# An attention-and-experts layer on eight cores: a root for each half of the tokens, a ones tile for the warm-up, one load for the first weights, and the third round's queries projected ahead of the first score

## Chip, cores and metric

The kernel runs on all 8 cores of one Trainium2 chip, four to a die. Each core works on one of eight sequences and there is no traffic between the cores. The metric is the device time in microseconds of the slowest core.

## What is computed

Each core computes one pre-norm transformer layer on 512 tokens of width 128:

```python
x = x + attention(layernorm(x))     # 16 heads of 64, one shared key/value head, rope, causal softmax, Wo
x = x + experts(layernorm(x))       # top 2 of 8 experts: a common SwiGLU (512 wide) with rank-16 updates per expert
```

with `layernorm(x) = (x - mean) / sqrt(var + 1e-5)`. All is in float32. Keys and values are one head of 64 each, so every query head attends to the same keys.

## The kernel before

The kernel is written for each engine as its own list of instructions, in a fixed order, with semaphores between the engines. Every engine works through its list in that order, so an instruction that waits holds up all behind it on its engine.

**Tiles.** The 512 tokens are four tiles of 128, in two halves of two tiles. The 16 heads are taken four at a time, in four couples. A round is one half with one couple, so there are eight rounds (`ROUNDS`); each has four steps (`s` = 0 to 3: two tiles times two pairs of heads), 32 steps in all, numbered `n`.

**The front.** SyncE (SP) loads half of x, the key/value weights `wkv`, the first couple's query weights, half 1's rope table, the last two couples' query weights, and then all later weights. ScalarE's own queue loads the other half of x, half 0's rope table and the second couple's query weights. TensorE waits for GpSimd's identity, then runs `WARM_UP` = 8 products of it that nobody reads. VectorE computes for each half the statistics (L411), variances (L418) and the centred tokens (L429); only then it adds epsilon for all four tiles (`guard_variances`, L423). GpSimd raises the four columns to the power -1/2 in one instruction (`roots`, L307), and VectorE refines that with one Newton step (`refine_roots` and `scales`, L453, L455, L445, L447). The reciprocal deviation isn't applied to the tokens but to the rope table (`scale_table`, L438) and to the values (`copy_values`, L838).

TensorE meanwhile turns the centred tokens (L1003), ScalarE copies them (L820), and TensorE projects keys and values (`project_keys`, L1018) and the first queries (`project_queries`, L1010). VectorE multiplies the keys by the scaled table (L511, L515) and then the queries (`scale_queries`, L476 and L477). The sum of their two products is built half by VectorE (`rotate_first_half`, L503; rounds 0 and 1) and otherwise by GpSimd (`rotate`, L316 and L317). TensorE transposes the rotated queries (`transpose_queries`, L1041); ScalarE rounds them (`high_queries`, L848 and L849; L854 and L855 for round 0) and VectorE takes the remainder (`split_queries`, L494 and L496; L484 and L487 for round 0). Rounded part and remainder go into the score products as two halves of a float32.

**A step.** TensorE multiplies queries and keys (`score`, L1059 and L1061). VectorE adds the mask and finds each row's maximum (`row_max`, L536). ScalarE takes exponents and row sums (`exponents`, L864). TensorE turns the probabilities (`turn_probs`, L1073), ScalarE copies them (`copy_turned`, L873), and TensorE multiplies by the values (`mix_values`, L1089).

**Between rounds.** VectorE inverts the row sums (L546) and, at the first step of the next round, transposes the inverses (`flip_inverse`, L552). SP writes them to DRAM with four transfers (L272), waits for these, and reads them back spread over 64 partitions each with two (L277) into `inv_wide`. Two rounds later than the probabilities, and ahead of that round's first row maximum, VectorE multiplies the mixed values by them (`scale_heads`, L568), and TensorE projects the heads with Wo (L1099).

**The order around the change.** In VectorE's list, at the first step of round r (1 to 6), `scale_queries(r + 1)` stands behind the flip, and at the third step `split_queries(r + 1)`. In TensorE's list, `project_queries(r + 1)` stands behind the first score of round r and `transpose_queries(r + 1)` behind the third. Round 1's queries are a case of their own: projected in the front, copied by ScalarE (`copy_late_queries`) and scaled by GpSimd (`scale_late_queries`). Half 1's keys are copied by ScalarE as well (`copy_late_keys`) and rotated by GpSimd (`rotate_late_keys`). The expert part follows the eight rounds.

Of the kernel before, what the change touches and what calls it, by code (L numbers as in the profile page):

```python
# [29 lines left out]
P = 128  # L30
S, D = 512, 128
NT = S // P
# [25 lines left out]
WARM_UP = 8  # L58
# [31 lines left out]
def layer(nc, x_dram, wkv_dram, wq_dram, wo_dram, gate_dram, down_drams, rope_dram, inv_dram, out_dram):  # L90
    with ExitStack() as ctx:
# [6 lines left out]

        ident = sb("ident", [P, P])
# [4 lines left out]
        wq = sb("wq", [P, H * DH])  # L104
        wkv = sb("wkv", [P, 3 * DH])
# [85 lines left out]
        projected = [psum[:, 1 if r == 1 else 6, :] for r in range(ROUNDS)]  # L191
# [29 lines left out]
        wq_loaded = [sem(f"wq_loaded{k}") for k in range(3)]  # L221
        wkv_loaded, wo_loaded, gate_loaded = (sem(n) for n in ("wkv_loaded", "wo_loaded", "gate_loaded"))
        expert_loaded = {n: sem(n + "_loaded") for n in names}
        w_high, w_split = sem("w_high"), sem("w_split")
        ident_ready, order_ready, power_ready = sem("ident_ready"), sem("order_ready"), sem("power_ready")
        mask_ready = sem("mask_ready")
# [29 lines left out]
        def _(sp):  # L256
            sp.dma_start(x[:, 0:2, :], x_dram[0:2 * P, :].rearrange("(i p) d -> p i d", p=P)).then_inc(x_loaded[0], 16)

            sp.dma_start(wkv[:, :], wkv_dram).then_inc(wkv_loaded, 16)
            sp.dma_start(wq[:, 0:4 * DH], wq_dram[:, 0:4 * DH]).then_inc(wq_loaded[0], 16)  # L260
            sp.dma_start(rope[:, 1, :, :, :], rope_dram[:, 1, :, :, :]).then_inc(rope_loaded[1], 16)
            sp.dma_start(wq[:, 8 * DH:], wq_dram[:, 8 * DH:]).then_inc(wq_loaded[2], 16)
# [24 lines left out]
        def _(pool):  # L287
# [66 lines left out]
            roots(0, slice(0, NT), 1)  # L354
# [4 lines left out]
            for r in range(1, ROUNDS):  # L359
# [5 lines left out]
                if r == COUPLES + 1:  # L365
                    roots(1, tiles(0), 2)
# [19 lines left out]
            roots(1, tiles(1), 3)  # L386
# [4 lines left out]
        def _(dve):  # L391
# [40 lines left out]
            def scale_table(a):  # L432

                dve.wait_ge(rope_loaded[a], 16)
                dve.wait_ge(rstd_ready, 1)
# [277 lines left out]
            rotate_first_half(0)  # L713
            scale_table(1)
# [3 lines left out]
            for n in range(STEPS):  # L718
# [25 lines left out]
                if r == COUPLES + 1 and s == 3:  # L744
                    refine_roots(1, tiles(0), 2)
# [30 lines left out]
            refine_roots(1, tiles(1), 3)  # L776
# [35 lines left out]
        def _(act):  # L812
# [17 lines left out]
            def copy_values(a):  # L830

                act.wait_ge(kv_in_psum, a + 1)
                act.wait_ge(rstd_ready, 1)
# [99 lines left out]
            act.dma_start(wq[:, 4 * DH:8 * DH], wq_dram[:, 4 * DH:8 * DH]).then_inc(wq_loaded[1], 16)  # L933
# [4 lines left out]
            copy_late_queries()  # L938
            for l in range(HT):
                high_first_queries(l)  # L940
            copy_late_keys()
            copy_values(0)
            copy_values(1)
            for n in range(STEPS):
# [3 lines left out]
                if n == 2 or (s == 2 and 1 <= r < ROUNDS - 1):  # L948
# [3 lines left out]
                exponents(n)  # L952
                if s < 2 and n >= 2:
# [45 lines left out]
        def _(pe):  # L999
# [6 lines left out]
            def project_queries(r):  # L1006
                a, c = divmod(r, COUPLES)
                for l in range(HT):
                    i = HT * a + l
                    last = nc.tensor.matmul(projected[r][:, l * 2 * P:(l + 1) * 2 * P], xnT[:, i * P:(i + 1) * P],  # L1010
                                            wq[:, c * 2 * P:(c + 1) * 2 * P], start=True, stop=True)
                last.then_inc(q_in_psum, 1)

            def project_keys(a):
                pe.wait_ge(xnT_ready, a + 1)
                for l in range(HT):
                    i = HT * a + l
                    last = nc.tensor.matmul(kv_ps[a][:, l, :, :].rearrange("p m d -> p (m d)"),  # L1018
                                            xnT[:, i * P:(i + 1) * P], wkv[:, :], start=True, stop=True)
                last.then_inc(kv_in_psum, 1)  # L1020

            def turn_keys(a):
                pe.wait_ge(k_rows_ready, a + 1)
                if a == 1:

                    pe.wait_ge(v_ready, 1)
# [5 lines left out]
            def transpose_queries(r):  # L1032
# [3 lines left out]
                if r == 1:  # L1036
                    pe.wait_ge(q_ready, 2)
# [374 lines left out]
```

## Time and profile before

| | |
|---|---|
| median of 3 runs | 139.25 us (139.09 to 139.76) |
| the profiled execution's own time | 139.06 us |
| its span (slowest core) | 137.2 us |
| spans of cores 0 to 7 | 135.6, 136.6, 137.1, 137.2, 134.5, 136.1, 135.5, 137.2 us |
| busy share of the span, core 7 | TensorE 91%, VectorE 71%, ScalarE 64%, GpSimd 28% |

The span is the time from a core's first instruction to its last; what lies around it belongs to starting and ending the program. The page of the profile shows the slowest core, here core 7, and the other cores were read from the same execution.

### The profile page before, as it was taken

What the parts mean: (1) busy time and instruction counts of PE and PEld (TensorE: products, weight loads), DVE (VectorE), ACT (ScalarE), POOL (GpSimd) and SP (SyncE); (2) the same over time, 40 slices, a digit from 0 to 9 for tenths busy, and PEclk for the clock granted to TensorE, in tenths of its full rate; (3) what the DMA queues carried; (4) which work ended last, traced back from release to release, by engine and by line L of the source; (5) the groups of instructions that cost most, each with busy time, mean ns of one, the idle gap of its engine ahead of it and who ended that gap; (6) DMA issues with size and microseconds to landing.
All of it is one profiled execution on the core that took longest, in us unless ns stands there. A gap on an engine that the chain in (4) does not pass through costs nothing.

```text
span 137.2 us, 2799 instructions; the slowest of 8 cores (134.5 to 137.2 us)
## 1 busy us (share of the span) xinstructions
PE 124.4 (91%) x892; PEld 105.5 (77%) x892; DVE 97.7 (71%) x361; ACT 88.5 (64%) x241; POOL 37.9 (28%) x64
## 2 busy tenths in 40 slices
PE   5856779696998999999999999999999999999992
PEld 5635668575796877897798789779789998999881
DVE  0768879559696987969896668865337897369923
ACT  3214997867878889999778789689614771079010
POOL 5026901504118063062209900000542000640000
PEclk9999689999999999999999999999999999999999
DMA  3699300020201102002001100200110000000001
GB/s 108 189 306 296 105 2 5 23 56 1 76 5 45 32 4 76 5 1 76 2 1 41 43 0 1 79 5 1 40 37 5 0 0 0 0 0 5 19 22 41
DMA packets 9343, 6.02 MB, mean 44 GB/s; under 512 B 1264, under 2 KB 8432, under 8 KB 9328
## 3 DMA queue, kind: packets, MB, share of 16 engines
q1 hardware_dynamic: 8768, 5.45, 13.4%
q10 hardware_dynamic: 560, 0.39, 1.1%
q8 instruction: 7, 0.11, 0.4%
q14 instruction: 8, 0.07, 0.2%
HBM read 5.54 MB, written 0.29 MB: 43 GB/s over the span
## 4 chain that ended last, share of the span: by engine, by line
PE 65%; DVE 12%; DMA 10%; issue 4%; SPq 3%; POOL 3%; ACT 2%; DVEq 0%; ACTq 0%; POOLq 0%
PE psum L1089 12%; PE psum L1073 10%; PE psum L1130 7%; PE psum L1132 7%; PE psum L1131 7%; PE psum L1059 6%; DMA inv_wide<-inverses 5%; PE psum L1061 5%; PE psum L1099 3%; DVE probs L536 3%; PE psum L1041 2%; DMA x<-in_x 2%; DMA inverses<-inv_turned 2%; SPq L272 2%; ACT probs L864 2%
## 5 line engine op out<-in xcount | busy, mean ns | idle before, releaser
L864 ACT ACTIVATE probs<-probs,neg_max 128x128 f32<-128x128 f32 (+3 forms) x64 | 35.3, 555 | 7.3 <-DVE neg_max L536 7.2
L536 DVE CUSTOM_DVE_ANT_0 probs<-psum,mask 128x128 f32<-128x128 f32 (+3 forms) x64 | 28.7, 487 | 9.5 <-PE psum L1061 9.2
L1059 PE MATMUL psum<-k_hi,q_split 128*128 128x256 f32 (+2 forms) x64 | 23.6, 378 | 2.4 <-DVE q_split L487 1.4
L873 ACT ACTIVATE probs_T<-psum 128x256 f32<-128x256 f32 (+3 forms) x32 | 22.2, 694 | 4.3 <-PE psum L1073 4.0
L1073 PE MATMUL psum<-ident,probs 128*128 128x128 f32 x160 | 23.0, 275 | 0.4 <-ACT probs_T L873 0.3
L1089 PE MATMUL psum<-probs_T,v 128*64 128x256 f32 (+1 forms) x192 | 20.6, 352 | 0.0
L1061 PE MATMUL psum<-k_lo,q_split 128*128 128x256 f32 (+2 forms) x64 | 20.5, 331 | 0.0
L1073 PEld LDWEIGHTS psum<-ident,probs 128*128 128x128 f32 x160 | 18.7, 142 | 2.3 <-issue 1.1
L1089 PEld LDWEIGHTS psum<-probs_T,v 128*64 128x64 f32 x192 | 12.4, 136 | 7.1 <-issue 2.0
L1059 PEld LDWEIGHTS psum<-k_hi,q_split 128*128 128x128 f32 x64 | 12.6, 197 | 5.3 <-issue 3.7
L316 POOL TENSOR_TENSOR q_rot<-q_cos,q_sin 128x256 f32<-128x256 f32 x6 | 4.4, 727 | 36.2 <-DVE q_sin L477 36.2
L1061 PEld LDWEIGHTS psum<-k_lo,q_split 128*128 128x128 f32 x64 | 12.7, 198 | 0.4
L864 ACT ACTIVATION_READ_ACCUMULATOR probs<-probs,neg_max 128x1 f32 x64 | 12.2, 191 | 0.0
L381 POOL TENSOR_TENSOR zm_hi<-mask_T,z_hi 128x256 fp32r<-128x256 f32 x4 | 2.9, 732 | 30.9 <-DVE zm_lo L655 30.9
L910 ACT ACTIVATE gated<-psum 128x256 f32<-128x256 f32 x16 | 6.0, 384 | 7.0 <-PE psum L1132 6.7
L568 DVE TENSOR_TENSOR heads_T<-psum,inv_wide 128x512 f32<-128x512 f32 x8 | 5.5, 691 | 6.7 <-DMA inv_wide<-inverses 5.1
L663 DVE TENSOR_TENSOR hidden<-gated,psum 128x256 f32<-128x256 f32 x16 | 6.6, 418 | 3.1 <-ACT gated L910 3.1
L1041 PE MATMUL psum<-ident,q_rot 128*128 128x128 f32 x32 | 5.6, 301 | 3.5 <-POOL q_rot L317 3.3
L1010 PE MATMUL psum<-wq,xnT 128*128 128x256 f32 x32 | 8.3, 382 | 0.3 <-DMA wq<-in_wq 0.3
L1099 PE MATMUL psum<-wo,heads_T 128*128 128x128 f32 x64 | 8.5, 276 | 0.0
L1099 PEld LDWEIGHTS psum<-wo,heads_T 128*128 128x128 f32 x64 | 8.0, 191 | 0.1
L1041 PEld LDWEIGHTS psum<-ident,q_rot 128*128 128x128 f32 x32 | 3.8, 150 | 5.3 <-POOL q_rot L317 4.5
(167 smaller groups left out, 266.7 us busy)
## 6 DMA issues: line engine op xcount, KB each, us to landing
inv_wide<-inverses SPq DMA_DIRECT2D x16, 128.0 KB, 3.1
wo<-in_wo SPq DMA_DIRECT2D x1, 512.0 KB, 9.7
inverses<-inv_turned SPq DMA_DIRECT2D x32, 1.0 KB
wq<-in_wq SPq DMA_DIRECT2D x1, 256.0 KB, 5.8
w_gate<-in_w_gate SPq DMA_DIRECT2D x1, 256.0 KB, 8.1
w_up<-in_w_up SPq DMA_DIRECT2D x1, 256.0 KB, 8.3
b_gate<-in_b_gate SPq DMA_DIRECT2D x1, 256.0 KB, 8.5
b_up<-in_b_up SPq DMA_DIRECT2D x1, 256.0 KB, 8.2
```

The lines of the kernel that those rows point to most:

```text
L536: nc.vector.tensor_tensor_reduce(out=probs[s][:, h, 0:(i + 1) * P], in0=scores(n)[:, h, 0:(i + 1) * P], in1=mask[:, S - (i + 1) * P:], sca ...
L864: nc.scalar.activation(at, at, ACT.Exp, bias=neg_max[:, s, h:h + 1], scale=-1.0, accum_out=row_sum[:, s, h:h + 1]).then_inc(exp_done, 1)
L873: nc.scalar.activation(probs_T[r % 2][:, 2 * p:2 * p + 2, 0:i + 1, l * P:(l + 1) * P], turned(m).rearrange("p h (j q) -> p h j q", q=P), A ...
L1041: last = nc.tensor.transpose(out, q_rot[:, 2 * s:2 * s + 2, :].rearrange("p h d -> p (h d)"), ident[:, :])
L1059: nc.tensor.matmul(out, q, k_hi[:, 0:seen_keys(i)], start=h == 0 or not together, stop=False, skip_group_check=True)
L1061: last = nc.tensor.matmul(out, q, k_lo[:, 0:seen_keys(i)], start=False, stop=h == 1 or not together, skip_group_check=True)
L1073: last = nc.tensor.transpose(turned(m)[:, h, j * P:(j + 1) * P], probs[s][:, h, j * P:(j + 1) * P], ident[:, :])
L1089: last = nc.tensor.matmul(mixed[h * DH:(h + 1) * DH, p * HS + lo:(p + 1) * HS], v[:, j, :], probs_T[r % 2][:, 2 * p + h, j, lo:HS], start= ...
L1099: last = nc.tensor.matmul(mixed[:, l * P:(l + 1) * P], heads_T[:, (p * HT + l) * P:(p * HT + l + 1) * P], wo[:, 2 * (r % COUPLES) + p, :], ...
L1130: nc.tensor.matmul(out, w_hi[n][:, at], hi, start=start, stop=False, **more)
L1131: nc.tensor.matmul(out, w_hi[n][:, at], lo, start=False, stop=False, **more)
L1132: return nc.tensor.matmul(out, w_lo[n][:, at], hi, start=False, stop=stop, **more)
```

## The change

It has four parts.

- **A root for each half.** `guard_variances` and GpSimd's `roots` run once for each half instead of once for all four tiles. Half 0's refinement follows half 1's centring as before; half 1's refinement and scales move behind `rotate_first_half(0)`. `rstd_ready` counts to 2, and what belongs to half 1 waits for 2.
- **Warm-up.** TensorE's warm-up products read a tile of ones that VectorE clears to 1.0 as its first instruction, and there are 9 of them. The identity is waited for behind them.
- **Joined first weights.** `wkv` and the first couple's query weights come in one load of 224 KB, laid out side by side in DRAM.
- **Round 2's queries.** TensorE projects them behind `transpose_queries(0)`, ahead of the first score, into the bank that held half 1's keys; therefore it waits there for the late keys' copy, for the first `v_ready` and for the last query weights. VectorE scales them at step 1 instead of step 4. They are transposed, rounded and split at step 5 instead of step 6. ScalarE copies the late keys and half 1's values ahead of rounding the first queries, and half 0's values behind it.

```diff
-WARM_UP = 8
+WARM_UP = 9
...
-        wq = sb("wq", [P, H * DH])
-        wkv = sb("wkv", [P, 3 * DH])
+        first_w = sb("first_w", [P, 7 * DH])
+        wkv = first_w[:, 0:3 * DH]
+        late_wq = sb("late_wq", [P, (H - 4) * DH])
+        wq = [first_w[:, 3 * DH:] if c == 0 else late_wq[:, (c - 1) * 2 * P:c * 2 * P] for c in range(COUPLES)]
...
-        projected = [psum[:, 1 if r == 1 else 6, :] for r in range(ROUNDS)]
+        projected = [psum[:, {1: 1, 2: 7}.get(r, 6), :] for r in range(ROUNDS)]
...
 # SP
-            sp.dma_start(wkv[:, :], wkv_dram).then_inc(wkv_loaded, 16)
-            sp.dma_start(wq[:, 0:4 * DH], wq_dram[:, 0:4 * DH]).then_inc(wq_loaded[0], 16)
+            sp.dma_start(first_w[:, :], first_w_dram).then_inc(first_w_loaded, 16)
...
 # GpSimd
-            roots(0, slice(0, NT), 1)
+            for a in range(HALVES):
+                roots(0, tiles(a), a + 1)
...
 # VectorE
-                dve.wait_ge(rstd_ready, 1)
+                dve.wait_ge(rstd_ready, a + 1)
...
+            nc.vector.memset(warm[:, :], 1.0).then_inc(warm_ready, 1)
             for k in range(2):
                 nc.vector.memset(row_inv[k][:, :], 1.0).then_inc(inv_cleared, 1)
             for a in range(HALVES):
                 row_stats(0, tiles(a))
                 variances(0, tiles(a))
+                guard_variances(0, tiles(a))
                 centre(tiles(a))
-            guard_variances(0, slice(0, NT))
-            refine_roots(0, slice(0, NT), 1)
-            scales(0, slice(0, NT)).then_inc(rstd_ready, 1)
+            refine_roots(0, tiles(0), 1)
+            scales(0, tiles(0)).then_inc(rstd_ready, 1)
             scale_table(0)
             rotate_keys()
             scale_queries(0)
             rotate_first_half(0)
+            refine_roots(0, tiles(1), 2)
+            scales(0, tiles(1)).then_inc(rstd_ready, 1)
             scale_table(1)
...
-                if s == 0 and 1 <= r < ROUNDS - 1:
+                if n == 1:
+                    scale_queries(2)
+                if s == 0 and 2 <= r < ROUNDS - 1:
                     scale_queries(r + 1)
...
-                if s == 2 and 1 <= r < ROUNDS - 1:
+                if n == ROUND_STEPS + 1 or s == 2 and 2 <= r < ROUNDS - 1:
                     split_queries(r + 1)
...
 # ScalarE
             copy_late_queries()
+            copy_late_keys()
+            copy_values(1)
             for l in range(HT):
                 high_first_queries(l)
-            copy_late_keys()
             copy_values(0)
-            copy_values(1)
...
-                if n == 2 or (s == 2 and 1 <= r < ROUNDS - 1):
+                if n == 2 or (s == 2 and 2 <= r < ROUNDS - 1):
                     high_queries(r + 1)
                 if s >= 2:
                     copy_turned(n - 2)
                 exponents(n)
+                if n == ROUND_STEPS + 1:
+                    high_queries(2)
...
 # TensorE
+            def fill(count):
+                for _ in range(count):
+                    nc.tensor.matmul(psum[:, 0, 0:P], warm[:, :], warm[:, :], start=True, stop=True)
+
+            pe.wait_ge(warm_ready, 1)
+            fill(WARM_UP)
             pe.wait_ge(ident_ready, 2)
-            for _ in range(WARM_UP):
-                nc.tensor.matmul(psum[:, 0, 0:P], ident[:, :], ident[:, :], start=True, stop=True)
             turn_tokens(0)
-            pe.wait_ge(wkv_loaded, 16)
+            pe.wait_ge(first_w_loaded, 16)
             project_keys(0)
-            pe.wait_ge(wq_loaded[0], 16)
             project_queries(0)
...
             transpose_queries(0)
+            pe.wait_ge(late_k_copied, 1)
+            pe.wait_ge(v_ready, 1)
+            pe.wait_ge(wq_loaded[1], 16)
+            project_queries(2)
             pe.wait_ge(k_ready, 1)
             pe.wait_ge(q_ready, 1)
...
-                if s == 0 and 1 <= r < ROUNDS - 1:
+                if s == 0 and 2 <= r < ROUNDS - 1:
                     project_queries(r + 1)
...
-                if s == 2 and 1 <= r < ROUNDS - 1:
+                if n == ROUND_STEPS + 1 or s == 2 and 2 <= r < ROUNDS - 1:
                     transpose_queries(r + 1)
```

## Rows read from the trace of the kernel before

**Rows 1.** The table of the cores: span, mean granted clock of TensorE.
```profile
core 1: 136.6 us, clock 1.000
...
core 4: 134.5 us, clock 1.000
...
core 7: 137.2 us, clock 0.988
```
**Rows 2.** Timeline of core 4: start, length, engine, line, operation [idle before, releaser].
```profile
47.95 0.66 PE L1041 MATMUL psum<-ident,q_rot 128*128 128x128 f32 x4
```
**Rows 3.** Chain of waits of core 7: start, length, what.
```profile
26.04 4.05 DMA inv_wide<-inverses
...
34.88 3.17 DMA inv_wide<-inverses
```
**Rows 4.** Timeline of core 7, from the start to the first score.
```profile
1.41 3.67 PE L1240 MATMUL psum<-ident 128*128 128x128 f32 x16 [1.41 <-POOL ident L292]
...
3.95 0.49 DVE L411 BATCH_NORM_STATS2 stats<-x 128x6 f32<-128x128 f32 x2 [2.96 <-DMA x<-in_x]
...
6.19 0.89 PE L1018 MATMUL psum<-wkv,xnT 128*128 128x192 f32 x4 [0.56 <-ACT xnT L820]
...
7.40 1.13 PE L1010 MATMUL psum<-wq,xnT 128*128 128x256 f32 x4 [0.33 <-DMA wq<-in_wq]
...
7.74 0.16 DVE L453 TENSOR_TENSOR norm_tmp<-norm_tmp 128x4 f32<-128x4 f32 x1 [1.23 <-POOL norm_tmp L307]
...
9.12 0.42 DVE L511 TENSOR_TENSOR k_scaled_by<-psum,rope 128x256 f32<-128x256 f32 x1
...
9.93 0.68 DVE L476 TENSOR_TENSOR q_cos<-psum,rope 128x512 f32<-128x512 f32 x1
...
14.41 0.35 PE L1059 MATMUL psum<-k_hi,q_split 128*128 128x256 f32 x1 [1.45 <-DVE q_split L487]
```
**Rows 5.** The power's line on core 7: duration in ns, least, median, most.
```profile
L307 POOL TENSOR_TENSOR norm_tmp<-norm_tmp,minus_half x3: 716/747/1037, 6.7 to 104.9; 128x2 f32<-128x2 f32 x2, 128x4 f32<-128x4 f32 x1
```
**Rows 6.** DMA issues of core 7: count, KB each, us from issue to landing.
```profile
rope<-in_rope ACTq DMA_DIRECT2D x1, 128.0 KB, 4.2
wq<-in_wq SPq DMA_DIRECT2D x1, 128.0 KB, 5.6
```
**Rows 7.** Timeline of core 1, front and round 1.
```profile
6.22 1.62 PE L1018 MATMUL psum<-wkv,xnT 128*128 128x192 f32 x4 [0.56 <-ACT xnT L820]
...
8.04 2.08 PE L1010 MATMUL psum<-wq,xnT 128*128 128x256 f32 x4 [0.20 <-DMA wq<-in_wq]
...
10.22 0.69 DVE L476 TENSOR_TENSOR q_cos<-psum,rope 128x512 f32<-128x512 f32 x1 [0.34 <-PE psum L1010]
...
17.58 0.42 DVE L536 CUSTOM_DVE_ANT_0 probs<-psum,mask 128x256 f32<-128x256 f32 x1 [0.48 <-PE psum L1061]
...
21.67 0.17 DVE L546 RECIPROCAL row_inv<-row_sum 128x2 f32<-128x2 f32 x1 [0.20 <-ACT probs L864]
21.87 0.21 DVE L552 STREAM_TRANSPOSE inv_turned<-row_inv 128x32 f32<-128x32 f32 x1
...
29.55 0.69 DVE L568 TENSOR_TENSOR heads_T<-psum,inv_wide 128x512 f32<-128x512 f32 x1 [1.15 <-DMA inv_wide<-inverses]
```
**Rows 8.** Timeline of core 7, round 1 to round 4.
```profile
18.09 0.42 DVE L536 CUSTOM_DVE_ANT_0 probs<-psum,mask 128x256 f32<-128x256 f32 x1 [1.32 <-PE psum L1061]
...
22.19 0.21 DVE L552 STREAM_TRANSPOSE inv_turned<-row_inv 128x32 f32<-128x32 f32 x1
...
22.33 0.66 DVE L476 TENSOR_TENSOR q_cos<-psum,rope 128x512 f32<-128x512 f32 x1
...
22.91 0.68 DVE L477 TENSOR_TENSOR q_sin<-psum,rope 128x512 f32<-128x512 f32 x1
...
30.11 0.69 DVE L568 TENSOR_TENSOR heads_T<-psum,inv_wide 128x512 f32<-128x512 f32 x1 [1.40 <-DMA inv_wide<-inverses]
...
50.67 0.66 PE L1041 MATMUL psum<-ident,q_rot 128*128 128x128 f32 x4
```

More of the change, by code:

```diff
@@ L96, in sem @@
             return ctx.enter_context(nc.semaphore(name))
+        warm = sb("warm", [P, P])
         ident = sb("ident", [P, P])
@@ L220, in layer @@
         rope_scaled, rstd_ready = sem("rope_scaled"), sem("rstd_ready")
-        wq_loaded = [sem(f"wq_loaded{k}") for k in range(3)]
-        wkv_loaded, wo_loaded, gate_loaded = (sem(n) for n in ("wkv_loaded", "wo_loaded", "gate_loaded"))
+        wq_loaded = [sem(f"wq_loaded{k}") for k in range(2)]
+        first_w_loaded, wo_loaded, gate_loaded = (sem(n) for n in ("first_w_loaded", "wo_loaded", "gate_loaded"))
         expert_loaded = {n: sem(n + "_loaded") for n in names}
@@ L225, in layer @@
         ident_ready, order_ready, power_ready = sem("ident_ready"), sem("order_ready"), sem("power_ready")
+        warm_ready = sem("warm_ready")
         mask_ready = sem("mask_ready")
@@ L365, in _ @@
                 if r == COUPLES + 1:
-                    roots(1, tiles(0), 2)
+                    roots(1, tiles(0), 3)
             def second_mask(a):
@@ L385, in _ @@
             second_mask(0)
-            roots(1, tiles(1), 3)
+            roots(1, tiles(1), 4)
             mask_inputs(1)
@@ L744, in _ @@
                 if r == COUPLES + 1 and s == 3:
-                    refine_roots(1, tiles(0), 2)
+                    refine_roots(1, tiles(0), 3)
                     normalise(tiles(0))
@@ L775, in _ @@
             hide(0, 2)
-            refine_roots(1, tiles(1), 3)
+            refine_roots(1, tiles(1), 4)
             hide(0, 3)
@@ L832, in copy_values @@
                 act.wait_ge(kv_in_psum, a + 1)
-                act.wait_ge(rstd_ready, 1)
+                act.wait_ge(rstd_ready, a + 1)
                 if a == 0:
@@ L1010, in project_queries @@
                     last = nc.tensor.matmul(projected[r][:, l * 2 * P:(l + 1) * 2 * P], xnT[:, i * P:(i + 1) * P],
-                                            wq[:, c * 2 * P:(c + 1) * 2 * P], start=True, stop=True)
+                                            wq[c], start=True, stop=True)
                 last.then_inc(q_in_psum, 1)
@@ L1018, in project_keys @@
                     last = nc.tensor.matmul(kv_ps[a][:, l, :, :].rearrange("p m d -> p (m d)"),
-                                            xnT[:, i * P:(i + 1) * P], wkv[:, :], start=True, stop=True)
+                                            xnT[:, i * P:(i + 1) * P], wkv, start=True, stop=True)
                 last.then_inc(kv_in_psum, 1)
@@ L1024, in turn_keys @@
                 if a == 1:
-                    pe.wait_ge(v_ready, 1)
+                    pe.wait_ge(v_ready, 2)
                 for l in range(HT):
@@ L1033, in transpose_queries @@
                 pe.wait_ge(q_rotated, r + 3 if r > 0 else 2)
-                if r == 1:
-                    pe.wait_ge(q_ready, 2)
+                if 1 <= r <= 2:
+                    pe.wait_ge(q_ready, r + 1)
                 for s in range(ROUND_STEPS):
@@ L1247, in _ @@
             turn_keys(0)
-            pe.wait_ge(wq_loaded[1], 16)
+            pe.wait_ge(wq_loaded[0], 16)
             project_queries(1)
@@ L1267, in _ @@
                     turn_keys(1)
-                if r == 1 and s == 0:
-                    pe.wait_ge(wq_loaded[2], 16)
-                if s == 0 and 1 <= r < ROUNDS - 1:
+                if s == 0 and 2 <= r < ROUNDS - 1:
                     project_queries(r + 1)
@@ L1281, in _ @@
                     pe.wait_ge(wo_loaded, 16)
-                    pe.wait_ge(late_k_copied, 1)
+                    pe.wait_ge(q_scaled, 3)
                     pe.wait_ge(v_ready, 2)
@@ L1382 @@
     attention = {
-        "wkv": np.concatenate([wk, wk_rot, wkv[:, DH:]], axis=1), "wq": wq, "wo": wo, "gate_w": gate_w.T,
+        "first_w": np.concatenate([wk, wk_rot, wkv[:, DH:], wq[:, :4 * DH]], axis=1), "late_wq": wq[:, 4 * DH:],
+        "wo": wo, "gate_w": gate_w.T,
     }
```

6 lines of the change are left out of this document (3 added, 3 removed).

## The prediction

> **What bounds the kernel now.** I read the table of the cores first: spans from 134.5 to 137.2 us, and the program ends with its slowest core [rows 1]. Then I looked for the point from which all cores take the same time. It is the transposition of the sixth round's queries: from there core 4 needs 134.5 - 47.95 = 86.5 us, core 7 needs 137.2 - 50.67 = 86.5 [rows 1, 2, 8]. So the 2.7 us between the cores arise before 51 us, and so must any gain: every edit of this change lies in the first 23 us, and what follows is handed on whole.
>
> The timeline of core 7 shows the front as one queue on VectorE: it waits for x until 3.95, works almost without a gap, waits 1.23 us for GpSimd's power (L453), scales the rope table, rotates the keys (9.12) and scales the first queries (9.93); TensorE's first score starts at 14.41 after waiting 1.45 us for VectorE's split [rows 4]. The chain of waits then runs through VectorE to the turned inverses of round 0, and from there over a round trip through DRAM, whose second half took 4.05 us the first time and 3.17 the next [rows 3]. VectorE stands 1.40 us at 30.11 waiting for it on core 7, and 1.15 on core 1, with the row maxima of round 2 queued behind [rows 7, 8]. From the flip of the inverses to that point are 30.11 - 22.19 = 7.92 us on core 7 and 29.55 - 21.87 = 7.68 on core 1. Hence round 1 is priced by one event: when that flip is issued. Work taken out of round 1 after the flip only lengthens the wait.
>
> **A root for each half.** The power of half 0 is now issued before half 1's statistics and centring. These are the same as half 0's, and the pair of centrings alone is the kind of work that stands between L411 and L453; the two statistics take 0.49 [rows 4]. The power itself shrinks from 1037 ns on 128x4 to about 747 on 128x2 [rows 5], so the 1.23 falls to about 0.94, and half 1's statistics, variance and centring (over 1 us by the same rows) cover that. What is left is one more guard on VectorE, like L453's 0.16. Gain: 1.23 - 0.16 = 1.07; keys could be rotated at 8.05 instead of 9.12, queries scaled at 8.86 instead of 9.93. Bounds: 0.94 is exposed if the cover fails (gain 0.13), and 1.23 at best.
>
> The second half's refinement, four operations of 0.16 or 0.64 us and their gaps, now stands after the first half's rotation. The cover is the path of the queries meanwhile over GpSimd, TensorE and ScalarE, for which VectorE waits before it splits; I take nothing, and 0.64 if the cover is gone. ScalarE's late values wait for this refinement, and the rounding of the first queries is queued behind them, so a late refinement would reach the score too: the same 0.64, not a second one.
>
> **Joined first weights.** The keys' projection now needs 224 KB instead of 96. Bounds by core 7's rows: not before the rope table of ScalarE's queue, of the same issue time, 1.31 + 4.2 = 5.5; not after today's first query weights, 1.79 + 5.6 = 7.4 [rows 6]. I take the middle, 6.45, because the joined load ends half a load earlier if rows of both queues are served in turn. The Trainium skill says so too: "DMA: Bandwidth & Descriptors", section "Queues, rings and completion order", has each DMA engine take turns between the queues packet by packet, so a load's place in its queue counts as well as its bytes; by that rule alone the joined load would land next to the rope table, at about 5.5, and the sum for half-clock cores below would improve by 0.2. No row here shows the turns themselves.
>
> At full speed the keys' and queries' projections take 0.89 and 1.13 [rows 4]: 6.45 + 2.02 = 8.47, before the 8.86 that VectorE wants. Nothing lost on core 7; at 7.4 the end is 9.42 and half the gain is gone. On core 1 the same matmuls take 1.62 and 2.08 [rows 7], so TensorE ran there at the lower of its two levels (1.2 against 2.4 GHz), though the mean granted clock of core 1 reads 1.000 [rows 1]; I go by the durations. From 6.45 the pair ends at 10.15; today it ends at 8.04 + 2.08 = 10.12, and VectorE already waits 0.34 for it. On such a core the root gains nothing: TensorE has become the front's bound. At the early bound it starts at 6.22 as today and ends at 9.92 (gain 0.2), at the late one, core 1's own 8.04, at 11.74 (loss 1.6).
>
> **Warm-up.** Sixteen instructions took 3.67 us from 1.41 [rows 4]; the ones tile frees them from GpSimd's identity and adds two, 0.46 at the same rate. VectorE's extra memset lies in its 2.96 us wait for x. TensorE so stops about when it does today, 5.1, and then idles until the joined load. Core 1 came out of today's warm-up at half speed and core 7 did not [rows 4, 7]; an earlier start speaks for more cores rising in time, the longer idle against it. I take no change in how many cores start slow. The Trainium skill, "TensorE: Matmul & The Clock Gate", section "What's actually happening", calls the throttled state the default, lifted by activity; that fits core 1's rows and is what the first rival below builds on.
>
> **Round 2's queries ahead.** The projection (four matmuls, 1.13 as at L1010) goes into TensorE's 1.45 us wait before the first score: nothing at full speed, 2.08 - 1.45 = 0.63 at half [rows 4, 7]. Its new waits (late keys copied, late values ready, the late weights) hold the first score back too; all of them end before that score by the order on ScalarE, or cost the 0.64 above. The scaling on VectorE moves from behind the flip to ahead of the third row maximum. It takes from 22.33 to 22.91 + 0.68 = 23.59, or 1.26 us [rows 8]. Before, it lay in the shadow of the round trip; now it lies ahead of the flip that starts the trip. What hides it is VectorE's idle time there: on core 1 0.48 + 0.20 = 0.68 [rows 7], so 0.58 is added to the flip; on core 7, whose mean granted clock is 0.988, that is 3.4 us at half, 1.32 [rows 1, 8], so nothing. Bounds 0 and 1.26; I take 0.58 for a core at full speed. The stall of TensorE for round 2's rotation goes, as GpSimd is done long before, but it lay inside the round trip: worth nothing.
>
> **The sum.** Core 7: -1.07 + 0 to the flip, 137.2 becomes 136.1. Core 1: 0 + 0.58, 136.6 becomes 137.2. The slowest core changes its name and keeps its time. With the load a little early on some slow core (0 to -0.2), the span is 137.0 to 137.2 against 137.2; the profiled execution took 139.06 us, 1.9 more than its span, so 138.9 to 139.1, beside a median of 139.25. I say 138.9. About 0.5% (0.7 us) is what a measurement can tell from no change.
>
> **Rivals.** *All cores start fast.* The earlier and longer warm-up raises every core before the projections; by the skill's page above, activity is what lifts the clock, and that would do it. Then core 1 gets -1.07 + 0.58 and core 7 -1.07: slowest span 136.1, time 138.0. For it: core 7's rows; against it: core 1 had 3.7 us of matmuls and stayed slow. 0.22. *The round trip is shorter.* Its 4.05 us are 0.88 over the next one's 3.17 [rows 3]; if that excess belongs to something that the new order no longer meets, every core that waits for the trip gains up to 0.88: 138.9 - 0.9 = 138.0, or 137.2 with the first rival. 0.15. *Slower: the joined load arrives late on a core at half clock.* At core 7's 7.4 the pair ends at 7.4 + 3.70 = 11.1, a loss of 1.0 on core 1, and 0.58 on top: 138.2, time 140.0; at 8.04, 140.6. It decides from a landing at about 7.2 on such a core. For it: today core 1's query weights came at 8.04. Against it: these are half a load behind the joined one. 0.20. *The forecast*, that TensorE and the moved scaling take what the root gives: 0.43, with 138.4 to 139.6 as its own range.
>
> Faster by over 0.5% takes the first two rivals, 0.37; within, 0.43; slower, 0.20. For the range I leave out 137.2 at the lower end and the 140.6 at the upper: 137.6 to 140.2.
>
> **What would show it.** Right: L453 no longer waits for the power; VectorE waits instead for TensorE's first projections on some core with matmuls of 2 us; the third row maximum stands directly behind the moved scaling; VectorE's wait for the inverses grows on most cores, and the distance from flip to scaled heads stays 7 to 8 us where it waits. Wrong: if that distance is near 6.5 everywhere, or if no core shows half-speed projections, the time falls by a microsecond; if the keys' projection begins after 7.2 with half-speed matmuls, it rises.

## The result, and the profile after

The changed kernel takes 142.56 us in the median (142.12 to 144.91, 4 runs) against 139.5 us for the kernel before on the same chip; the ratio is 1.021, 95% interval 1.0153 to 1.0267. The profiled execution took 142.12 us. The forecast was 138.9 us, with a range of 137.6 to 140.2. Here and below a median is over all executions and a ratio over those in the undisturbed state alone, which is why the two can differ, most of all for pool_later, where five of twelve executions count as undisturbed.

The table of the cores, as in [rows 1]: span and mean granted clock.

```profile
core 1: 138.3 us, clock 0.975
...
core 3: 140.3 us, clock 0.987
core 4: 138.8 us, clock 0.975
...
core 7: 140.0 us, clock 0.975
```

Every core is longer, cores 1 and 4 by 1.7 and 4.3 us [rows 1], so no single late core explains it. The timeline of core 7 answers to [rows 4] and [rows 8] (start, length, engine, line, operation, [idle before, releaser]; between the rows shown some of other engines are left out). On VectorE L417 is the statistics, L459, L461, L451 and L453 are the refinement, L444 scales the table, L482 the queries, L509 rotates half of them, L490 and L493 split them, L558 is the flip, L574 scales the heads. On GpSimd L312 is the power, L322 a rotation, L335 and L336 scale the late queries. On TensorE L1031 projects keys and values, L1023 queries, L1072 is the score, L1054 transposes queries; ScalarE's L849 copies the values.

```profile
3.62 0.49 DVE L417 BATCH_NORM_STATS2 stats<-x 128x6 f32<-128x128 f32 x2 [2.49 <-DMA x<-in_x]
...
6.00 0.79 POOL L312 TENSOR_TENSOR norm_tmp<-norm_tmp,minus_half 128x2 f32<-128x2 f32 x1 [0.45 <-DVE norm_tmp L429]
6.15 0.15 DVE L459 TENSOR_TENSOR norm_tmp<-norm_tmp 128x2 f32<-128x2 f32 x1
6.33 0.16 DVE L461 TENSOR_TENSOR norm_tmp<-norm_tmp 128x2 f32<-128x2 f32 x1
6.53 0.17 DVE L451 TENSOR_SCALAR norm_tmp<-norm_tmp 128x2 f32<-128x2 f32 x1
...
6.89 1.65 PE L1031 MATMUL psum<-first_w,xnT 128*128 128x192 f32 x4 [1.16 <-DMA first_w<-in_first_w]
...
10.31 0.69 DVE L482 TENSOR_TENSOR q_cos<-psum,rope 128x512 f32<-128x512 f32 x1 [0.77 <-PE psum L1023]
...
11.63 0.43 DVE L509 TENSOR_TENSOR q_rot<-q_cos,q_sin 128x256 f32<-128x256 f32 x1
11.68 0.96 POOL L322 TENSOR_TENSOR q_rot<-q_cos,q_sin 128x256 f32<-128x256 f32 x1 [4.89 <-DVE q_sin L483]
11.97 0.68 DVE L459 TENSOR_TENSOR norm_tmp<-norm_tmp 128x2 f32<-128x2 f32 x1
12.69 0.16 DVE L461 TENSOR_TENSOR norm_tmp<-norm_tmp 128x2 f32<-128x2 f32 x1
12.81 1.26 POOL L335 TENSOR_TENSOR q_cos<-heads_T,rope 128x512 f32<-128x512 f32 x1 [0.17 <-POOL q_rot L322]
12.88 1.21 DVE L451 TENSOR_SCALAR norm_tmp<-norm_tmp 128x2 f32<-128x2 f32 x1
14.03 1.26 POOL L336 TENSOR_TENSOR q_sin<-heads_T,rope 128x512 f32<-128x512 f32 x1
14.13 1.18 DVE L453 TENSOR_TENSOR rstd<-norm_tmp 128x2 f32<-128x2 f32 x1
15.40 0.52 ACT L849 ACTIVATE v<-psum,rstd 128x64 f32<-128x64 f32 x2 [2.83 <-DVE rstd L453]
...
16.02 1.25 PE L1023 MATMUL psum<-late_wq,xnT 128*128 128x256 f32 x4 [2.68 <-issue]
...
17.73 0.55 PE L1072 MATMUL psum<-k_hi,q_split 128*128 128x256 f32 x1 [0.46 <-DVE q_split L493]
...
26.04 0.21 DVE L558 STREAM_TRANSPOSE inv_turned<-row_inv 128x32 f32<-128x32 f32 x1
...
32.65 0.69 DVE L574 TENSOR_TENSOR heads_T<-psum,inv_wide 128x512 f32<-128x512 f32 x1 [0.72 <-DMA inv_wide<-inverses]
...
53.08 0.66 PE L1054 MATMUL psum<-ident,q_rot 128*128 128x128 f32 x4
```

What the reader is to see stands between 11.97 and 15.31. The four operations of the second half's refinement have the same size as those of the first half at 6.15, but take 0.68, 0.16, 1.21 and 1.18 us in place of 0.15 to 0.17, and 3.34 in all with their gaps. The long ones end with GpSimd's: 12.88 + 1.21 = 14.09 beside 12.81 + 1.26 = 14.07, and 14.13 + 1.18 = 15.31 beside 14.03 + 1.26 = 15.29. ScalarE's late values wait 2.83 us for the last of them, and TensorE stands 2.68 us.

The path of core 7 from mark to mark, from these rows and [rows 1, 4, 8], each line being a difference of two starts:

| core 7, us | before | after | change |
|---|---|---|---|
| start to x | 3.95 | 3.62 | -0.33 |
| x to scaling of the first queries | 5.98 | 6.69 | +0.71 |
| to the first score | 4.48 | 7.42 | +2.94 |
| to the flip | 7.78 | 8.31 | +0.53 |
| to the scaled heads | 7.92 | 6.61 | -1.31 |
| to the sixth round's transposition | 20.56 | 20.43 | -0.13 |
| to the end of the span | 86.5 | 86.9 | +0.4 |

The sum is 2.8 us, from 137.2 to 140.0. The line of 2.94 is common to seven cores: on them the first score follows the queries' scaling by 7.41 to 7.44 us, where seven cores of before have 4.48 to 4.50; on core 3, the slowest, it is 5.94 (see below). The table of windows for core 7 shows what TensorE's pause does next (stretch, its length, busy time and instructions of TensorE's matmuls, its weight loads, VectorE, ScalarE and GpSimd, then TensorE's granted clock, DMA share and GB/s).

```profile
14.00:16.00 2.00, 0.00 (x0) 0.01 (x1) 1.86 (x3) 0.60 (x3) 1.92 (x3) 1.00 0.51 172
16.00:18.00 2.00, 1.52 (x5) 0.97 (x6) 1.92 (x6) 1.84 (x6) 1.54 (x3) 0.71 0.03 6
18.00:20.00 2.00, 1.91 (x9) 1.62 (x9) 1.49 (x8) 0.70 (x4) 0.00 (x0) 0.50 0.00 0
```

TensorE (first busy column) did nothing from 14 to 16, and its granted clock then falls to 0.50, which is 1.2 GHz, in the middle of the first scores. The other cores show the same link: on all seven cores with a pause of 2.67 or 2.68 us the clock falls, within it or soon behind it, to 0.50 to 0.56 in a stretch of 2 us; on core 3, whose pause is 0.49 us, it reads 1.00 from 14 to 24 us, and a matmul of the first score takes 0.28 us in place of core 7's 0.41.

### The profile page after: what moved, and what is told of

Read it like the earlier page. It is cut to its first block, busy times and chain, and to the rows that moved or that the text cites. A ratio compares the mean times of both kernels' runs of the same rounds, so it can differ in the third digit from the quotient of the medians.

```text
span 140.3 us, 2813 instructions; the slowest of 8 cores (137.3 to 140.3 us)
## 1 busy us (share of the span) xinstructions
PE 127.5 (91%) x894; PEld 108.7 (77%) x894; DVE 99.8 (71%) x367; ACT 88.6 (63%) x241; POOL 38.4 (27%) x65
## 4 chain that ended last, share of the span: by engine, by line
PE 54%; DVE 15%; DMA 15%; issue 5%; SPq 4%; ACT 4%; POOL 1%; DVEq 0%; ACTq 0%
PE psum L1102 8%; DMA inv_wide<-inverses 8%; PE psum L1086 7%; PE psum L1143 7%; PE psum L1145 7%; PE psum L1144 6%; DMA first_w<-in_first_w 5%; PE psum L1072 4%; DVE probs L542 4%; PE psum L1074 4%; DMA inverses<-inv_turned 3%; ACT probs L875 2%; PE psum L1023 2%; SPq L277 2%; PE psum L1112 2%
## 5 line engine op out<-in xcount | busy, mean ns | idle before, releaser
L1072 PE MATMUL psum<-k_hi,q_split 128*128 128x256 f32 (+2 forms) x64 | 23.5, 377 | 2.8 <-DVE q_split L502 2.1
L1086 PE MATMUL psum<-ident,probs 128*128 128x128 f32 x160 | 23.5, 278 | 0.4 <-ACT probs_T L884 0.3
L1072 PEld LDWEIGHTS psum<-k_hi,q_split 128*128 128x128 f32 x64 | 12.6, 197 | 5.8 <-DVE q_split L502 2.4
L321 POOL TENSOR_TENSOR q_rot<-q_cos,q_sin 128x256 f32<-128x256 f32 x6 | 4.4, 731 | 36.2 <-DVE q_sin L483 36.2
L574 DVE TENSOR_TENSOR heads_T<-psum,inv_wide 128x512 f32<-128x512 f32 x8 | 5.5, 691 | 7.3 <-DMA inv_wide<-inverses 5.7
L322 POOL TENSOR_TENSOR q_rot<-q_cos,q_sin 128x256 f32<-128x256 f32 x8 | 6.1, 758 | 6.3 <-DVE q_sin L483 6.2
L1054 PE MATMUL psum<-ident,q_rot 128*128 128x128 f32 x32 | 5.5, 298 | 2.4 <-POOL q_rot L322 1.9
L1023 PE MATMUL psum<-late_wq,xnT 128*128 128x256 f32 x24 | 7.1, 424 | 0.5 <-ACT late_kv L839 0.5
```

The lines of the kernel that those rows point to most:

```text
L1072: nc.tensor.matmul(out, q, k_hi[:, 0:seen_keys(i)], start=h == 0 or not together, stop=False, skip_group_check=True)
L1086: last = nc.tensor.transpose(turned(m)[:, h, j * P:(j + 1) * P], probs[s][:, h, j * P:(j + 1) * P], ident[:, :])
```

## The experiments

*Theory 1*: the second half's refinement collides with GpSimd. *Theory 2*: the third round's queries ahead of the first score cost the time. *Theory 3*: the joined load and first projections at half clock do.

**pool_waits.** GpSimd starts the late queries only after the refinement.
```diff
 # GpSimd, scale_late_queries
                 pool.wait_ge(rope_scaled, HT)
+                pool.wait_ge(rstd_ready, 2)
                 pool.wait_ge(late_q_copied, 1)
```


> The changed kernel with one wait more: GpSimd starts the scaling of the late queries only when the second half's scales are written. Theory 1 (the four 128x2 operations of the second half's refinement run beside GpSimd's two 1.26 us multiplications and end only with them): three of the four go back to 0.16 to 0.2 us each, the first score comes about 2.2 us sooner after the first queries' scaling (7.4 to 5.2 us), and the time is about 140.3 us. Theory 2 (the third round's queries ahead of the first score, with their projection and scaling, cost the time by themselves): the first score stays 7.4 us behind, and the time stays at 142 to 142.6 us. Theory 3 (the joined load and the half clock at the first projections): no change either, 142 to 142.6 us.

Measured: 142.36 us, ratio to before 1.0193 (1.0158 to 1.0228). As a forecast of theory 1 this missed. The timeline of core 0 shows why.
```profile
10.39 0.69 DVE L460 TENSOR_TENSOR norm_tmp<-norm_tmp 128x2 f32<-128x2 f32 x1
...
11.51 0.16 DVE L454 TENSOR_TENSOR rstd<-norm_tmp 128x2 f32<-128x2 f32 x1
11.78 2.60 DVE L445 TENSOR_SCALAR rope<-rope,rstd 128x128 f32<-128x128 f32 x2
...
11.81 1.27 POOL L336 TENSOR_TENSOR q_cos<-heads_T,rope 128x512 f32<-128x512 f32 x1 [0.74 <-DVE rstd L454]
13.03 1.26 POOL L337 TENSOR_TENSOR q_sin<-heads_T,rope 128x512 f32<-128x512 f32 x1
```
The refinement is short again from its second operation on. But the next operation of VectorE, the scaling of the table (0.48 us for both parts where GpSimd is idle), now stands beside GpSimd's pair and takes 2.60. The first score comes 7.01 us after the queries' scaling. So the theory was too narrow: the stall isn't the refinement's own, it falls on what stands there. That this goes by work in SBUF alone is tested by refine_psum below.

**one_root.** One root and one refinement for all four tiles; the other three parts stay.
```diff
-            for a in range(HALVES):
-                roots(0, tiles(a), a + 1)
+            roots(0, slice(0, NT), 1)
...
-            refine_roots(0, tiles(1), 2)
-            scales(0, tiles(1)).then_inc(rstd_ready, 1)
             scale_table(1)
```


> The changed kernel with one root and one refinement for all four tiles again, as before; warm-up on ones, joined load and third round's queries ahead stay. Theory 1: the first queries' scaling comes 1.1 us later, but the first score follows it in 4.5 to 5 us in place of 7.4: 142.4 + 1.1 - 2.7 = about 140.8 us. Theories 2 and 3: the root's gain is lost and nothing comes back, about 143.5 us.

Measured: 139.46 us, ratio 0.9942 (0.9906 to 0.9979), 1.3 us under theory 1's sum. The first score follows in 4.48 to 4.62 us on seven cores, in 4.94 on core 5, where the clock read 0.50 from 12 to 14 us. The root for each half is the part that costs; the other three together do not.

**root_alone.** The kernel before with a root for each half and nothing else.
```diff
...
-            guard_variances(0, slice(0, NT))
-            refine_roots(0, slice(0, NT), 1)
-            scales(0, slice(0, NT)).then_inc(rstd_ready, 1)
+            refine_roots(0, tiles(0), 1)
+            scales(0, tiles(0)).then_inc(rstd_ready, 1)
             scale_table(0)
...
             rotate_first_half(0)
+            refine_roots(0, tiles(1), 2)
+            scales(0, tiles(1)).then_inc(rstd_ready, 1)
             scale_table(1)
```


> The kernel before with a root for each half alone, the second refinement where the change has it, behind the first half of the rotation. Theory 1: 1.1 us won up to the first queries' scaling and 2.5 us lost behind it, about 139.4 + 1.4 = 140.8 us, with the four small operations at over 2.5 us in all. Theories 2 and 3: the root is a plain gain, about 138.3 to 138.7 us.

Measured: 142.75 us, ratio 1.0213 (1.0176 to 1.025): the whole loss from this part alone, and more than the sum of theory 1 gave. The timeline of core 0 has the two long operations without the other three parts:
```profile
12.88 1.21 DVE L446 TENSOR_SCALAR norm_tmp<-norm_tmp 128x2 f32<-128x2 f32 x1
14.13 1.18 DVE L448 TENSOR_TENSOR rstd<-norm_tmp 128x2 f32<-128x2 f32 x1
```

**round2_back.** The third round's queries at their old places.
```diff
             transpose_queries(0)
-            pe.wait_ge(late_k_copied, 1)
-            pe.wait_ge(v_ready, 1)
-            pe.wait_ge(wq_loaded[1], 16)
-            project_queries(2)
...
-                if n == 1:
-                    scale_queries(2)
-                if s == 0 and 2 <= r < ROUNDS - 1:
+                if s == 0 and 1 <= r < ROUNDS - 1:
                     scale_queries(r + 1)
```


> The changed kernel with the third round's queries projected, scaled, transposed and split where the kernel before has them, and ScalarE's order as before; root for each half, joined load and warm-up stay. Theory 1: the small operations stay long and the first score stays about 7 us behind the first queries' scaling, only the scaling moved ahead of the flip (1.3 us) comes back: 141 to 141.5 us. Theory 2: all of the loss comes back, 138.5 to 139.5 us. Theory 3: 142 to 142.6 us.

Measured: 142.48 us, ratio 1.0165 (1.0125 to 1.0205). Nothing comes back: the first score stays 7.42 to 7.44 us behind on all eight cores. Theory 2 falls, and so do the 1.3 us that theory 1 had set aside for the moved scaling.

**pool_later.** The pool_waits idea, with GpSimd waiting for the table's scaling too.
```diff
 # GpSimd, scale_late_queries
-                pool.wait_ge(rope_scaled, HT)
+                pool.wait_ge(rope_scaled, NT)
```


> The changed kernel with one count changed: GpSimd starts the scaling of the late queries only when VectorE has scaled both halves of the table (four parts in place of two). Theory 1, as the last runs left it (an operation of VectorE that takes all its tensors from SBUF and one of GpSimd that does the same keep each other out, so the stall falls on whichever such operation of VectorE stands beside the two 1.26 us multiplications): now none stands beside them, the refinement and the table's scaling take 0.2 and 0.25 us each, the first score follows the first queries' scaling after 5.1 to 5.4 us in place of 7.4, and the time is about 140.2 us. Rival (the stretch is long for another reason, as the clock or the order of ScalarE): 142 to 142.6 us.

The first score follows in 4.88 to 4.91 us, a little sooner than the 5.1 to 5.4 expected. The timeline of core 3:
```profile
11.11 0.17 DVE L451 TENSOR_SCALAR norm_tmp<-norm_tmp 128x2 f32<-128x2 f32 x1
11.32 0.16 DVE L453 TENSOR_TENSOR rstd<-norm_tmp 128x2 f32<-128x2 f32 x1
11.58 0.48 DVE L444 TENSOR_SCALAR rope<-rope,rstd 128x128 f32<-128x128 f32 x2
...
12.15 1.27 POOL L335 TENSOR_TENSOR q_cos<-heads_T,rope 128x512 f32<-128x512 f32 x1 [1.28 <-DVE rope L444]
```
The same operations in the same order on VectorE, with GpSimd's multiplications moved behind them, are short: theory 1 holds in its wider form, as far as the order inside one execution shows. Measured: the profiled execution took 139.31 us, the ratio is 0.994 (0.9891 to 0.9989), the median of its twelve executions 140.98. So the time of this version is not settled; why it scatters more than the others' stays open.

**refine_early.** The second refinement while GpSimd is idle.
```diff
             scale_table(0)
+            refine_roots(0, tiles(1), 2)
+            scales(0, tiles(1)).then_inc(rstd_ready, 1)
             rotate_keys()
             scale_queries(0)
             rotate_first_half(0)
-            refine_roots(0, tiles(1), 2)
-            scales(0, tiles(1)).then_inc(rstd_ready, 1)
             scale_table(1)
```


> The changed kernel with the second half's refinement right behind the first scaling of the table, while GpSimd is idle; all the rest stays. Theory 1: the four operations take 0.16 to 0.2 us each, the first queries' scaling comes 0 to 0.7 us later than in the changed kernel (0 where the projection is late), the first score 4.5 us behind it, and the time is 138.5 to 139.2 us. Rival: as the changed kernel, 142 to 142.6 us.

Measured: 139.39 us, ratio 0.9951 (0.9914 to 0.9988), just above the expected 138.5 to 139.2. The first score follows in 4.48 to 4.50 us on all cores. The refinement is now paid for ahead of the queries' scaling, which comes 5.27 us after x on core 1, against 4.71 in the changed kernel.

**refine_pool.** The second refinement on GpSimd itself.
```diff
 # GpSimd, behind roots(0, tiles(1), 2)
+            pool.tensor_tensor(b, root, root, ALU.mult).then_inc(late_step, 1)
+            pool.wait_ge(late_step, 1)
+            pool.tensor_tensor(b, b, var, ALU.mult).then_inc(late_step, 1)
...
+            pool.tensor_tensor(rstd[0][:, at], root, b, ALU.mult).then_inc(late_rstd, 1)
             rotate(0)
...
```


> The changed kernel with the second half's refinement on GpSimd, in the 3 us between its second root and the first rotation, as five operations of 128x2 (five and not four, since the factor and the constant are tiles there). Theory 1: VectorE loses nothing, the first queries' scaling stands where the changed kernel has it and the first score 4.5 us behind it: 138.0 to 138.8 us, if GpSimd's five operations take under 0.5 us each. Rival: as the changed kernel, 142 to 142.6 us.

Measured: 139.92 us, ratio 0.9977 (0.9935 to 1.0019), short of the expected 138.0 to 138.8, although the first score follows in 4.47 to 4.50 us. On the slowest core, 7, and on cores 1 and 6 the first projections run at half speed; core 1's TensorE:
```profile
6.80 1.65 PE L1044 MATMUL psum<-first_w,xnT 128*128 128x192 f32 x4 [1.06 <-DMA first_w<-in_first_w]
8.24 1.91 PE L1036 MATMUL psum<-first_w,xnT 128*128 128x256 f32 x4
```
Keys take 1.65 and queries 1.91 us where full speed takes 0.9 and 1.03, so the queries are scaled at 10.27, against 8.16 to 8.55 on four of the five cores at full speed. But this isn't the whole limit: core 3, the second slowest, projected at full speed, and its trip from flip to heads took 8.05 us, that of core 7 8.65.

**one_root_load_warm.** The joined load and the warm-up on ones alone, added to the kernel before. As an edit of the changed kernel it is one_root and round2_back together.
```diff
...
-            guard_variances(0, tiles(a))
+            guard_variances(0, slice(0, NT))
...
-            project_queries(2)
...
-                if n == 1:
-                    scale_queries(2)
```

> The kernel before with the joined first load and the warm-up on ones alone: one root for all tiles, the third round's queries at their old places. Against the kernel with one root and the other three parts (0.994 of before): if the queries ahead cost the 0.6 us that the prediction took for the moved scaling, this is about 138.9 us (0.990); if they gain about as much, about 140 us (1.000); if they do nothing, 139.4 us.

Measured: 139.37 us, ratio 0.9988 (0.9954 to 1.0022). Beside one_root's 0.9942 the two intervals overlap, and the medians are almost equal (139.46 there): what the queries ahead gain or cost in time is not settled by these runs.

**refine_psum.** The disputed wait by itself: the intermediate b of the second refinement moved from SBUF to PSUM.
```diff
                 b, root = (norm_tmp[k][:, m, at] for m in (1, 2))
+                if k == 0 and at.start:
+                    b = psum[:, 3, 400:400 + HT]
```


> The changed kernel, with the intermediate of the second half's refinement in an unused corner of PSUM: same four operations, same place in VectorE's order, same 128x2 size. The first reads two tensors of SBUF, the second and fourth one of SBUF and one of PSUM, the third PSUM alone. Theory 1 (only operations with all their tensors in SBUF are shut out by GpSimd's multiplications): the first stays at 0.6 to 0.7 us beside the rotation, the second to fourth take 0.2 us or less with GpSimd's 1.26 us multiplication running beside them, and the stall moves to the next operation on SBUF alone, the two scalings of the table, at over 2 us; the time stays near 142 us. Rival (VectorE is held up beside GpSimd whatever it reads, or the small operations wait for something else): they stay at 1.2 us each.

Its two executions took 140.36 and 143.79 us, too few to tell a time from; the first score follows in 6.43 to 6.50 us. The timeline of core 0:
```profile
10.59 0.69 DVE L463 TENSOR_TENSOR psum<-norm_tmp 128x2 f32<-128x2 f32 x1
11.31 0.17 DVE L465 TENSOR_TENSOR psum<-psum,norm_tmp 128x2 f32<-128x2 f32 x1
11.42 1.26 POOL L335 TENSOR_TENSOR q_cos<-heads_T,rope 128x512 f32<-128x512 f32 x1 [0.17 <-POOL q_rot L322]
11.51 0.17 DVE L453 TENSOR_SCALAR psum<-psum 128x2 f32<-128x2 f32 x1
11.71 0.16 DVE L455 TENSOR_TENSOR rstd<-norm_tmp,psum 128x2 f32<-128x2 f32 x1
11.98 2.02 DVE L444 TENSOR_SCALAR rope<-rope,rstd 128x128 f32<-128x128 f32 x2
```
Here L453 and L455 are the changed kernel's L451 and L453. They run at 0.17 and 0.16 us in the middle of GpSimd's multiplication from 11.42 to 12.68; in the changed kernel the same two took 1.21 and 1.18. The next one with all its tensors in SBUF, L444, takes 2.02 us for its two parts in place of 0.48. Beside these multiplications it is where the operands lie that decides, not the size or the place in the order.

**root_early.** The kernel before with the root for each half, its second refinement placed as in refine_early, nothing else.
```diff
...
             scale_table(0)
+            refine_roots(0, tiles(1), 2)
+            scales(0, tiles(1)).then_inc(rstd_ready, 1)
             rotate_keys()
...
```

> The kernel before with a root for each half, the second refinement right behind the first scaling of the table: no other part of the change. Theory 1: the root is then a gain: keys' scaling 0.4 us sooner where the projections run at full speed, nothing where they run at half speed; no loss behind it; 139.0 to 139.8 us, 0.994 to 1.000 of before. Rival (the root for each half costs something else as well): over 141 us, as the root alone with the refinement in the change's place.

Measured: 138.52 us, below the 139.0 to 139.8 expected, beside 139.35 for the kernel before; ratio 0.9975 (0.9935 to 1.0016), inside the 0.994 to 1.000 expected. In the change's place the same part gave 1.0213. The loss is gone; that the root for each half gains by itself isn't shown, as the interval includes 1.

**refine_pool_fill, refine_early_fill.** Three matmuls on ones behind the first transposes.
```diff
             turn_tokens(0)
+            fill(3)
             pe.wait_ge(first_w_loaded, 16)
```


> The kernel with the second refinement on GpSimd, and three more matmuls on ones between the first transposes and the wait for the first weights. Theory A (what now sets the slowest core is that its first projections run at half speed, keys 1.62 us in place of 0.9 and queries 1.91 in place of 1.03): keys take 0.9 us on all eight cores, the latest core's first queries' scaling comes at 8.9 in place of 10.3 us, and the time is 138.5 us or less. Theory B (the round trip of the reciprocals takes back what comes sooner): the same clock, but 139.2 us or more.

> The kernel with the second refinement right behind the first scaling of the table, with the same three matmuls on ones ahead of the first projections. Theory A: all keys at 0.9 us, the latest core's first queries' scaling at 8.9 in place of 10.3 us, 138.3 to 138.8 us. Theory B: 139.0 us or more.

Measured: 137.82 us, ratio 0.9891 (0.9847 to 0.9935), and 138.56 us, ratio 0.9931 (0.9903 to 0.9959). Core 1 of refine_pool_fill:
```profile
5.15 0.83 PE L1264 MATMUL psum<-warm 128*128 128x128 f32 x6
5.88 0.89 PE L1044 MATMUL psum<-first_w,xnT 128*128 128x192 f32 x4
6.61 1.03 PE L1036 MATMUL psum<-first_w,xnT 128*128 128x256 f32 x4
```
On all eight cores of both, keys take 0.82 to 0.92 us and queries 1.03. In refine_pool_fill the first queries are scaled between 8.22 and 8.56 on every core, and the slowest span is 135.9 us, against 137.2 [rows 1] and 140.3. Theory A holds, in both times too. But the trip from flip to heads takes 7.15 us in the mean of the cores, as before, and took 7.56 in refine_pool, so part of the gain over refine_pool (0.9977) lies in the trip. For refine_early (0.9951) the gain of the three matmuls is within the intervals. refine_pool_fill is faster than both kernels, and 1.1% faster than the one before.

## Why the prediction was wrong

The step that failed is the second half's refinement: "four operations of 0.16 or 0.64 us and their gaps ... I take nothing, and 0.64 if the cover is gone". It took 3.34 us on core 7, and the first score came 2.94 us later behind the queries' scaling. I priced the operations by their rows at a time when GpSimd was idle, and did not ask what GpSimd does at the new place: the rotation and the two late multiplications, started by the queries' scaling just ahead. The trace of the kernel before held both the price and the cover, in rows of core 7 that I didn't use:

```profile
8.61 0.48 DVE L438 TENSOR_SCALAR rope<-rope,rstd 128x128 f32<-128x128 f32 x2
...
11.29 0.96 POOL L317 TENSOR_TENSOR q_rot<-q_cos,q_sin 128x256 f32<-128x256 f32 x1 [3.58 <-DVE q_sin L477]
...
11.59 0.94 DVE L438 TENSOR_SCALAR rope<-rope,rstd 128x128 f32<-128x128 f32 x2
...
13.40 0.42 DVE L484 TENSOR_TENSOR q_split<-psum,q_split 64x256 fp32r<-64x256 f32 x1 [0.54 <-ACT q_split L854]
```

The same scaling of the table takes 0.48 us with GpSimd idle and 0.94 beside its rotation. And the cover, VectorE's own wait ahead of the split, was 0.54 us; I gave no number for it, and the 1.45 that I quoted is TensorE's wait for VectorE. On core 7 of the changed kernel the second scaling of the table starts at 15.41, where the refinement now stands from 11.97: 3.44 us, less the 0.54, is 2.90 of the 2.94.

pool_later and refine_early show that the same operations away from it delay the first score behind the queries' scaling by 0.4 us or nothing, refine_psum that the conflict is over operands in SBUF. The Trainium skill has the rule, in "SBUF — State Buffer", section "Who interferes with whom": VectorE with two SBUF inputs contends with a GpSimd instruction that reads SBUF, VectorE in a mode that uses both of its ports contends with GpSimd, and of the latter it says "Whoever issues first gets the shared pair for the whole instruction". The trace agrees for the long operations: 1.21 us where a free engine takes 0.17. It differs beside GpSimd's power, where operations with two SBUF inputs ran at 0.15 and 0.16 us (last section).

Point by point:

- *What bounds the kernel.* Mostly right. From the sixth round's transposition seven of the cores again take one time, 86.9 us (core 3 87.4), but 0.4 more than before. The 0.4 is absent in root_early (134.7 - 48.13 = 86.6 on core 0) and present in one_root_load_warm (135.1 - 48.24 = 86.9), so it comes with the load or the warm-up; in which way stays open.
- *The root's gain.* Right, as far as the queries' scaling: 1.07 forecast at full speed; on core 0 from x to that scaling 4.91 us after (8.16 - 3.25) and 5.99 before, though at half speed there, 1.08 less. Cores 1, 5 and 6 took 4.71 to 4.89. Core 4, also at full speed, won 0.45, since its first weights came at 7.10. On core 7, at half speed this time, there was none, as forecast for such a core.
- *"The same 0.64, not a second one."* ScalarE's late values and TensorE did wait for the refinement, with no second wait on VectorE's path: the first score (17.73) follows VectorE's split. But behind TensorE's 2.68 us pause the clock fell, a charge I had not listed. From first score to flip core 7 takes 8.31 us, against 7.85 on core 3, whose clock stayed up, so 0.46 goes with the clock. one_root, with the same order, takes 7.43 on core 0; in the 0.42 between them stands a wait of VectorE ahead of the third round's scaling, 0.34 us on core 7 and 0.36 on core 3, that one_root lacks and for which the profile names no cause.
- *Joined load.* Taken 6.45, bounds 5.5 to 7.4. The keys' projection began between 6.24 and 7.10 on seven cores; on core 3 at 7.79, after a load of 6.5 us, with matmuls at half speed. That is the mechanism of the slower rival, and on core 3 it cost 1.5 us up to the queries' scaling (7.97 against 6.48 on that core before). The half-speed pair took 3.35 us there (7.79 to 11.14), not the 3.70 of my sum, since the two overlap. Being late, three of its four small operations fell into a pause of GpSimd (0.16 to 0.17 us each, 13.63 to 14.19), so that it lost 1.45 us behind that mark in place of 2.94. It does not explain the result: cores without it lost 2.9 us to the score, and one_root has the same load at 0.994.
- *Warm-up.* As taken: three cores projected their first keys at half speed before (0, 1, 5) and three after (2, 3, 7). That three matmuls ahead of the projections would go with full speed on all eight, as in both fill runs, I had not considered.
- *Queries ahead.* 0.58 was too much: score to flip is 7.43 us on core 0 of one_root and 7.15 on core 0 of one_root_load_warm, which differs by this part alone, so 0.28.
- *The trip.* It shortened to 6.68 us in the mean of the cores (7.15 before) when it began later; no run here isolates why, and it hid half a microsecond of the loss. I had named a trip near 6.5 everywhere as a sign of a faster kernel; here seven cores came to between 6.17 and 6.72 in a slower one.

## What to carry to other kernels

Before a VectorE operation is moved, look at what GpSimd does at its new place: beside GpSimd's rotation and multiplications here, an operation of 0.16 us with all its tensors in SBUF cost up to the whole of GpSimd's 1.26, and taking one such operation away handed the stall to the next. Price it from a row that has the same neighbour, or put it where GpSimd is idle, on GpSimd itself, or on operands in PSUM. When a repair does not bring its full gain, look for the limit on the slowest core alone; here the clock of two matmul groups was part of it.

## What the runs showed of the hardware

- Not every GpSimd operation shuts VectorE out. During the power on 128x2 (6.00 to 6.79) three refinement operations of the first half ran at 0.15 to 0.17 us, with all tensors in SBUF, by the spans that the profile gives.
- GpSimd is lengthened too: its rotation of 128x256 takes 0.96 us at 11.68 on core 7, begun behind VectorE's rotation (11.63), and 0.72 at 15.37 on the same core, begun ahead of VectorE's scaling of the table (15.41), which then takes 0.96 in place of 0.48.
- The mean granted clock does not show a slow start: refine_pool's core 1 reads 1.000 and projected its keys in 1.65 us, against 0.89 in refine_pool_fill.
